# The first group of a one-core transformer block: o_proj and residual by halves of its sequences, the second group's x transposed behind the maximum

**Profile.** The page is one execution under the profiler, slowest core; times in us unless marked ns, Lnnn a source line. Parts: engine busy times, 40 slices in busy tenths (PEclk is TensorE's granted clock), DMA queues, the critical chain, the costliest instruction groups (busy, mean ns, idle before and its releaser), DMA issues.

```text
span 492.1 us, 12003 instructions
## 1 busy us (share of the span) xinstructions
PE 474.8 (97%) x4562; PEld 403.1 (82%) x4562; DVE 381.3 (77%) x807; ACT 243.7 (50%) x372; POOL 272.7 (55%) x189
## 2 busy tenths in 40 slices
PE   7899999999999999999999999999999999999992
PEld 4668678898879888898888988888888988889991
DVE  5889776578877889778877788777896798684767
ACT  3883755256452655437462654537453476413441
POOL 3268545644578443955458444764538545626573
PEclk9999999999999999999999999999999999999997
DMA  8473096202732054400934036310634015400113
GB/s 195 158 198 114 1 221 144 50 2 49 211 75 78 1 151 105 140 9 0 242 57 106 0 88 168 110 39 0 178 95 132 0 22 151 131 1 7 38 47 84
DMA packets 36045, 44.24 MB, mean 90 GB/s; under 512 B 3120, under 2 KB 31024, under 8 KB 36016
## 3 DMA queue, kind: packets, MB, share of 16 engines
q1 hardware_dynamic: 36016, 43.85, 34.6%
HBM read 35.18 MB, written 4.47 MB: 81 GB/s over the span
## 4 chain that ended last, share of the span: by engine, by line
PE 84%; DVE 8%; POOL 3%; ACT 3%; issue 2%; DVEq 0%; ACTq 0%; POOLq 0%
PE banks L724 31%; PE banks L743 17%; PE banks L489 8%; PE banks L595 5%; PE banks L524 5%; PE banks L672 5%; PE banks L636 3%; PE banks L641 3%; PE banks L583 2%; POOL gh L1726 1%; PE banks L560 1%; DVE smax L1294 1%; PE banks L695 1%; DVE act_t L1410 1%; DVE act_t L1414 1%
## 5 line engine op out<-in xcount | busy, mean ns | idle before, releaser
L724 PE MATMUL banks<-x2s,gh 128*128 128x512 f32 x672 | 167.5, 397 | 1.1 <-ACT x2s L1044 0.8
L724 PEld LDWEIGHTS banks<-x2s,gh 128*128 128x128 f32 x672 | 122.8, 188 | 28.4 <-issue 1.2
L1694 POOL TENSOR_TENSOR hs<-act_t,hs 128x512 fp32r<-128x512 f32 x56 | 71.9, 1284 | 132.1 <-ACT hs L1020 103.1
L743 PE MATMUL banks<-wout,hs 128*128 128x256 f32 x672 | 91.9, 286 | 0.5 <-POOL hs L1694 0.5
L743 PEld LDWEIGHTS banks<-wout,hs 128*128 128x128 f32 x672 | 85.4, 188 | 5.3 <-POOL hs L1694 0.7
L1020 ACT ACTIVATE hs<-act_t 128x512 fp32r<-128x512 f32 x56 | 35.4, 631 | 70.3 <-DVE act_t L1388 70.3
L1013 ACT ACTIVATE act_t<-banks 128x512 f32<-128x512 f32 x56 | 33.6, 600 | 67.2 <-PE banks L724 65.2
L1384 DVE SCALAR_TENSOR_TENSOR act_t<-act_t,banks 128x512 f32<-128x512 f32 x56 | 38.4, 686 | 29.7 <-ACT act_t L1013 29.2
L1311 DVE RECIPROCAL work_c<-banks 128x512 f32<-128x512 f32 x14 | 47.0, 3355 | 2.9 <-PE banks L636 2.9
L1388 DVE SCALAR_TENSOR_TENSOR act_t<-act_t,banks 128x512 f32<-128x512 f32 x56 | 38.5, 687 | 4.9 <-PE banks L724 0.6
L489 PE MATMUL banks<-xs,wqk 128*128 128x512 f32 x168 | 41.2, 394 | 0.7 <-ACT xs L949 0.7
(11 more groups left out here) (145 smaller groups left out, 771.9 us busy)
## 6 DMA issues: line engine op xcount, KB each, us to landing
xtok<-x_in SPq DMA_DIRECT2D x8, 512.0 KB, 5.1
work_c<-xn SPq DMA_DIRECT2D x16, 256.0 KB, 3.5
xres<-x_in SPq DMA_DIRECT2D x8, 512.0 KB, 6.9
row_aa<-rows_dram SPq DMA_DIRECT2D x16, 256.0 KB, 6.8
row_af<-rows_dram SPq DMA_DIRECT2D x16, 256.0 KB, 7.3
row_b<-rows_dram SPq DMA_DIRECT2D x16, 256.0 KB, 6.1
shift<-rows_dram SPq DMA_DIRECT2D x16, 256.0 KB, 6.0
y<-final SPq DMA_DIRECT2D x7, 512.0 KB, 3.2
```

The lines of the kernel that those rows point to most:

```text
L724: last = mm(banks[:, base + part, :], gh[:, a, k, w:w + P], x2s[:, b, k, :], start=(n == 0), stop=(n == 5))
L743: last = mm(banks[:, t // 2, D * (t % 2):D * (t % 2) + D], hs[:, c % 2, b, P * t:P * t + P], wout[:, a, c, :], start=(c == 0 and a == b an ...
L1694: tt(hs[:, c % 2, 1, :], act_t[:, c % 2, :], hs[:, c % 2, 0, :].bitcast(F32), ALU.subtract)\
```

**Old kernel.**

| what | value |
|---|---|
| measured time, median of 3 | 494.04 us |
| profiled execution, its own time | 493.85 us |
| its span in the trace | 492.1 us |
| TensorE busy | 474.8 us (97%) |
| VectorE, GpSimd, ScalarE busy | 381.3, 272.7, 243.7 us |
| granted TensorE clock, mean | 0.994 |
| TensorE busy in 30 to 40, 40 to 50, 50 to 60 us | 9.81, 9.86, 8.88 us |

**Reference program.**

```python
def ada(x, gw, bw):                       # t: conditions, one row per sequence
    return (t @ gw.T)[:, None] * x * rsqrt(mean(x * x) + 1e-6) + (t @ bw.T)[:, None]
xs = ada(x, attn_gamma_w, attn_beta_w)
q, k, v = (heads(xs @ W.T) for W in (W_q, W_k, W_v))
x = x + (t @ attn_alpha_w.T)[:, None] * (merge(softmax(0.25 * q @ k.T) @ v) @ W_o.T)
xs = ada(x, ffn_gamma_w, ffn_beta_w)
x = x + (t @ ffn_alpha_w.T)[:, None] * ((silu(xs @ gate_w.T) * (xs @ hidden_w.T)) @ out_w.T + out_b)
out = (x - mean(x)) * rsqrt(var(x) + 1e-5) * lnw + lnb + tanh(t @ lin_w.T + lin_b)[:, None]
out = out * lnw + lnb
```

**Patch.** The four quarters of the first attention are ordered by halves of the sequences: first both halves of the heads for sequences 0 to 3, then for 4 to 7. Reciprocals, products, the cuts of o, o_proj, residual and the sums of squares follow by halves of the sequences, in other PSUM banks. The second x is transposed right behind the last scores for the maximum, and VectorE scales it ahead of the first reciprocal. Half of the second k (one of two column blocks) is put amid o_proj, the other half behind it, then all four tiles of v; q moves behind the transposes of x2. Weight chunk 5 is cut high by VectorE, the other chunks' cuts and two loads change places, and the dummies go from 5, 10 and 5 to 2, 0 and 4.

```diff
-WARM_LOADS, WARM_LAST_MAX, WARM_MAX, WARM_OUTPUT, WARM_NORM = 3, 2, 5, 10, 5
+WARM_LOADS, WARM_LAST_MAX, WARM_MAX, WARM_NORM = 3, 2, 2, 4
 BLOCKS = 2 * CH
 LAG = 3
 V_EARLY = 3
 ZEROED = 1
 HALF = TOK // 2
-FIRST_O = (6, 1)
+FIRST_DEN, FIRST_O, FIRST_PROJ = (7, 4), (6, 5), 0
+FIRST_ORDER = tuple((h, part) for part in range(2) for h in range(2))
+CUT_ON_DVE = (5,)
...
-            return (4, 6, 4, 2)[n] if later(g) else 4 - 2 * (n % 2)
+            return (4, 6, 4, 2)[n] if later(g) else 2 - 2 * (n // 2)
 
         def quarter(part):
 
             return slice(HALF * part, HALF * part + HALF)
 
+        def bank_of_proj(g):
+
+            return 6 if later(g) else FIRST_PROJ
+
         def bank_of_q(g):
 
-            return 4 if rowed(g) else 0
+            return 4 if later(g) else 0
 
         def bank_of_v(g):
 
-            return 2 if later(g) else 6
+            if not later(g):
+                return 6
+            return 2 if rowed(g) else 0
+
+        def bank_of_k(g):
+
+            return 4 if rowed(g) or not later(g) else 2
...
-            move_v(0)
             load_stage(5)
             load_stage(6)
             sp.wait_ge(setup_dve, SETUP_ALPHAS)
             sp.dma_start(rows_dram[:, 0:R_SHIFT, :], rows[:, 0:R_SHIFT, :]).then_inc(rows_stored, 16)
-            load_res(0)
+            move_v(0)
             sp.wait_ge(rows_stored, 16)
             load_aa(0)
+            load_res(0)
...
-                    pe.wait_ge(p_ready, 3)
+                    pe.wait_ge(k_ready, 4)
...
-                    pe.wait_ge(p_ready, 4)
+                    pe.wait_ge(x2_steps, X2)
                 project_v(base, range(V_EARLY if later(g) else TT))
+                if not rowed(g) and later(g):
+                    project_v(base, range(V_EARLY, TT))
...
+            def first_scores(m):
+
+                h, part = FIRST_ORDER[m]
+                n = 2 * h + part
+                if m == 0:
                     pe.wait_ge(selectors_ready, 1)
                     wait_for_scores(0)
-                elif n >= 2:
-                    pe.wait_ge(p_ready, n - 1)
+                elif m >= 2:
+                    pe.wait_ge(p_ready, m - 1)
...
+            def first_sums(m):
+
+                h, part = FIRST_ORDER[m]
+                pe.wait_ge(p_ready, m + 1)
+                if part:
+                    pe.wait_ge(recip_first, h + 1)
                 elif h:
-                    pe.wait_ge(recip_first, 1)
+                    pe.wait_ge(xn_beta, 1)
                 for j in range(J):
-                    last = mm(banks[32 * j:32 * j + 32, 0 if part else 7, quarter(part)], cst[:, C_BLK:C_BLK + 32],
-                              pt[:, 4 * part:4 * part + 4, j, :], start=True, stop=True)
+                    last = mm(banks[32 * j:32 * j + 32, FIRST_DEN[h], quarter(part)], cst[:, C_BLK:C_BLK + 32],
+                              pt[:, 4 * h:4 * h + 4, j, :], start=True, stop=True)
                 last.then_inc(den_mm if part else den_first, 1)
...
-            def first_values(h, part):
-
-                if h == 0:
+            def first_values(m):
+
+                h, part = FIRST_ORDER[m]
+                if m == 0:
                     pe.wait_ge(v_ready, 4)
-                for b in range(4 * part, 4 * part + 4):
+                if part:
+                    pe.wait_ge(o_steps, h + 1)
+                for b in range(4):
+                    n = 4 * part + b
                     for j in range(J):
-                        last = mm(banks[32 * j:32 * j + 32, FIRST_O[h], L * b:L * b + L], vblk[:, b, J * h + j],
-                                  pt[:, b, j, :], start=True, stop=True)
+                        last = mm(banks[32 * j:32 * j + 32, FIRST_O[h], L * n:L * n + L], vblk[:, n, J * h + j],
+                                  pt[:, 4 * h + b, j, :], start=True, stop=True)
                 last.then_inc(o_mm if part else o_first, 1)
...
+                    for half, hi, lo in ((0, o_hi_first, o_lo_first), (1, o_hi, o_lo)):
+                        pe.wait_ge(hi, 2)
+                        tile(2 * half, range(4))
+                        tile(2 * half + 1, range(4))
+                        if not half:
+                            pe.wait_ge(xs_hi, 2)
+                            project_qk(1, 1, bank_of_k(1), k_mm, (0,))
+                        pe.wait_ge(lo, 2)
+                        tile(2 * half, range(4, 6))
+                        tile(2 * half + 1, range(4, 6)).then_inc(op_mm, 1)
+                    return
...
-            def second_kq():
-
-                pe.wait_ge(xs_hi, 2)
-                for low in range(2):
-                    for which, base, done in ((1, 4, k_mm), (0, bank_of_q(1), q_mm)):
-                        for m in range(G):
-                            c = D * which + P * m
-                            for n in ((4, 5) if low else range(4)):
-                                k, a, b = passes[n]
-                                if b and which:
-                                    pe.wait_ge(xs_lo, 2)
-                                last = mm(banks[:, base + m, :], wqk[:, a, k, c:c + P], xs[:, b, k, :],
-                                          start=(n == 0), stop=(n == 5))
-                        if low:
-                            last.then_inc(done, 1)
-
             def head(g):
 
                 if rowed(g):
                     k_proj(g)
                 else:
-                    second_kq()
+                    project_qk(g, 1, bank_of_k(g), k_mm, (1,))
                 v_proj(g)
+                if not rowed(g):
+                    pe.wait_ge(x2_stats, TT)
+                    warm_up(wqk[:, 0, 0], WARM_NORM, 7)
                 transpose_x2(g - 1)
                 if rowed(g):
                     ffn_out(g - 2, CH - 1)
-                    q_proj(g)
-                else:
-                    pe.wait_ge(k_ready, 4 * g + 4)
-                    warm_up(wqk[:, 0, 0], WARM_NORM, 5)
+                q_proj(g)
 
             def first():
 
@@ -823,23 +833,23 @@
                 pe.wait_ge(v_out, 1)
                 warm_up(wqk[:, 0, 0], WARM_LAST_MAX, 7)
                 scores_for_max(0, 3)
+                transpose_x(1)
                 warm_up(wqk[:, 0, 0], WARM_MAX, 7)
                 pe.wait_ge(max_ready, 4)
                 pe.wait_ge(identb_ready, 2)
                 transpose_max(0)
                 first_scores(0)
                 first_scores(1)
-                first_sums(0, 0)
-                first_values(0, 0)
-                first_sums(0, 1)
+                first_sums(0)
+                first_values(0)
+                first_sums(1)
                 first_scores(2)
-                first_values(0, 1)
+                first_values(1)
                 first_scores(3)
-                for part in range(2):
-                    first_sums(1, part)
-                    first_values(1, part)
-                transpose_x(1)
-                warm_up(wqk[:, 0, 0], WARM_OUTPUT, 2)
+                first_sums(2)
+                first_values(2)
+                first_sums(3)
+                first_values(3)
                 o_proj(0)
...
+            def keep_v_second():
+
+                act.wait_ge(v_mm, 3)
+                nc.scalar.activation(v_kept[:, :], banks[:, bank_of_v(1):bank_of_v(1) + 2, :]
+                                     .rearrange("p k n -> p (k n)"), ACT.Copy).then_inc(v_out, 2)
...
+            def first_exp(m):
+
+                h, part = FIRST_ORDER[m]
+                act.wait_ge(st_mm, m + 1)
+                if part:
+                    act.wait_ge(o_first, h + 1)
+                exp_of(bank_of_st(0, 2 * h + part), 4 * h)
...
+            def first_o_split(m):
+
+                h, part = FIRST_ORDER[m]
+                act.wait_ge(o_steps, m + 1)
+                nc.scalar.activation(os_[:, 0, h, quarter(part)], work_c[:, 1, quarter(h)], ACT.Copy)\
+                    .then_inc(o_hi if part else o_hi_first, 1)
...
+                cut_hi(2)
                 pair_k(0, range(2))
+                cut_hi(3)
                 pair_q(0)
                 keep_v(0)
-                par_k()
+                par_k(0)
                 act.wait_ge(zeroed, ZEROED)
                 place_v_kept(0)
-                cut_hi(2)
+                cut_hi(4)
                 place_v_swapped(0)
-                exp(0, 0)
-                exp(0, 1)
-                cut_hi(3)
-                cut_hi(4)
-                exp(0, 2)
-                exp(0, 3)
-                o_split(0, 0)
-                cut_hi(5)
-                o_split(0, 1)
+                first_exp(0)
+                first_exp(1)
+                xs_split(1)
+                first_exp(2)
                 cut_hi(6)
+                first_exp(3)
+                for m in range(4):
+                    first_o_split(m)
                 cut_hi(7)
-                xs_split(1)
...
-            def first_normalise(h):
-
-                if h == 0:
+            def first_reciprocal(m):
+
```

(151 more changed lines are left out.)

29 lines of the change are left out of this document (7 added, 22 removed).

**After the run.** About level: a run takes 0.37% less time than it did.

The changed kernel takes 492.33 us, the median of 20 runs from 491.17 to 494.82; the kernel before took 494.10 us in 20 runs beside it. The ratio is 0.9963 with a 95% interval from 0.9953 to 0.9973: 1.8 us faster, where 2.9 us were forecast. The profiled execution took 492.63 us, with a span of 490.8 us for 492.1.

The account below looks back on a forecast made before the run. A chain of waits through GpSimd, TensorE and VectorE bounds the way to the first gate product, TensorE each group behind it. The gate starts near 52.4 us for 55.32, 2.9 us earlier and kept, giving 491.1 us, range 489.3 to 493.0.

Parts of the forecast that it names:

- 2.9 us were forecast: At the first group's gate product: start near 52.4 us for 55.32, 2.9 us earlier.
- q into the 2.65 us in which x2 is shifted and cut behind its transposes: Ahead of the gate product: q, half of 5.65 us, lies in the 2.65 us of beta and split, not ahead of transposes.
- The scaling of the second x (2.7 us of VectorE) off the place behind the last product.: On VectorE: 2.7 us of scaling move from behind the first group's last product to ahead of the reciprocals, in partly waiting time.
- The last product at about 40.9 us and the residual "right there" at 41.: On VectorE: the first group's last product ends at about 40.9 us; residual and norm start right there.
- The last product's own sum (40.3, or 40.9 with GpSimd's cuts).: On VectorE: 28.0 + 2.8 + 1.1 + four reciprocals of 1.7 + four half products of 0.4, about 40.3 us; cuts make it 40.9.
- The chunk's copy on VectorE: Ahead of the reciprocals: one weight copy moved to VectorE takes 1.1 us, if as long as on ScalarE.
- The wait for GpSimd's cuts: At the last product: GpSimd's reordered cuts, 2.4 us each, make its second half wait to about 40.9 us.
- "Residual and norm, 8.3 us": On VectorE behind the last product: residual and norm take 8.3 us, so x2 is scaled at 49.3 us for 51.62.
- the last transpose 0.3 us behind the scaling: On TensorE: with x2 scaled at 49.3 us, the last transpose ends near 49.6 us.
- "Behind it TensorE bounds each group, so this should be kept.": Behind the gate product: TensorE bounds each group, so the gate's 2.9 us earlier start should be kept.
- the missing rest of v: In the first main step on TensorE: v work moved away was filler for a feed chain; its absence gives little.
- The named way to a slower kernel, TensorE's clock behind missing dummies.: Between 32 and 41 us: TensorE waits, clock halves, o_proj, k and v take about 4 us more, near 495.0 us; slower 0.05.

**Why the prediction was right in direction and mostly in kind, and where it lost more than a third.**

The forecast was 491.1 us with a range of 489.3 to 493.0; the kernel takes 492.33 us for 494.10, ratio 0.9963 (0.9953 to 0.9973).

- **Main cause of the gain: q and VectorE's scaling no longer stand between the first group's attention and its gate product.** From the first group's scores to its gate product the trace shows 27.50 us before and 25.57 us after. The forecast put q into the 2.65 us in which x2 is shifted and cut behind its transposes. It lies there: the transposes end at 51.01 and q at 53.77. With q put back ahead of the transposes (and two dummies behind them for the four ahead), five of ten runs took 494.3 to 494.7 us and the median was 495.37 us, a ratio of 1.0013 to the kernel before (0.9992 to 1.0035): the gain is gone. Part of the loss is TensorE's clock, which fell to half behind a wait of 1.63 us, so that the gate product's twelve matmuls took 4.82 us for 3.45; up to their start, q's place was worth 1.8 us (25.82 us from scores to gate, against 24.04 us with q behind the transposes, both without the gap told of below). The order by halves of the sequences, k's place and the missing dummies were not tried alone, so their shares are not known.
- **The scaling of the second x (2.7 us of VectorE) off the place behind the last product.** Right. With four products of the same form put back there the kernel took 495.54 us. Part of that is TensorE's clock, which fell to half behind a wait of 2.63 us; with ten dummies in that wait the median was 494.72 us, a run at full clock took 493.50 us, and its stretch from scores to gate was 2.0 to 2.3 us longer than without the products. This price and that of q overlap and can't be added.
- **The last product at about 40.9 us and the residual "right there" at 41.** This is the step that failed: the product ended at 41.3 and the residual started at 42.44 us. The forecast put nothing between the two and took TensorE to run the values, o_proj and the half of k amid it without a break; the residual waited 1.11 us for o_proj, since TensorE had stood still for 1.49 us inside a run of 32 value matmuls. The cause is a late instruction fetch: the 16 KB packet with the block of instructions that begins at that matmul started 4.1 us behind the first matmul of the block before, among the loads of row_aa, the residual x and two weight chunks. The change had moved three of these into this time: row_aa is issued at 25.6 us for 32.9, the chunks at 27.7 and 33.9 us for 34.3 and 41.0. Before the change the packet of the same place started 1.0 us behind, and there was no gap. With the residual x and the chunks held until the second exponential, the packet started 0.83 us behind, the gap was gone, and scores to gate took 24.04 us. That is 3.46 us less than before the change; an estimate with the changed kernel's scores, 0.2 us later, gives 3.25 us at the gate, even more than the 2.9 us of the forecast. In time the gap's price is not shown: that kernel's median was 492.19 us in five runs.
- **The last product's own sum (40.3, or 40.9 with GpSimd's cuts).** That 41.3 lies near it is partly luck. The chunk's copy on VectorE was oversized, 0.69 us for 1.1. The wait for GpSimd's cuts did not come: they were done when the reciprocals were. In their place VectorE waited 0.96 and 0.93 us for TensorE's sums, which the forecast had at nothing; without the gap it waited 0.98 us once, and the product ended 12.2 us behind the first scores, where the forecast had 12.9.
- **"Residual and norm, 8.3 us", and the last transpose 0.3 us behind the scaling.** The first took 7.75 us (42.44 to 50.19), mainly as the first sum of squares took 0.42 us for 1.27. The second took 0.82 us (50.19 to 51.01): v could start only behind the second half's residual and ran to 49.20, and four dummies kept TensorE to 50.14, when most of x2 was scaled.
- **"Behind it TensorE bounds each group, so this should be kept."** Nearly: 1.7 us at the gate (53.60 for 55.32) were 1.3 us in the span (490.8 for 492.1 us). In place of the missing rest of v TensorE waited 0.39 us for VectorE, as the forecast had it: a filler. At 74 to 79 us GpSimd's addition to x2, now earlier, ran beside VectorE's rsqrt steps; three of them took 1.13, 2.32 and 1.83 us for 0.17, and TensorE waited 0.37 us. With the addition held, the trace won 0.4 us back; the median, 492.38 us, did not show it.
- **The named way to a slower kernel, TensorE's clock behind missing dummies.** It did not come in the profiled execution, whose granted clock was 1.00 in every window from 12 to 100 us. It does lie near: with all loads held until the first exponential it was 0.5 from 41.1 to 44.5 us behind a gap of 2.21 us, and with the four extra products from 48.6 to 52.0 us behind a wait of 2.63 us.

By the section "Instruction fetch mechanics" of the Trainium skill's page "Runtime: NRT & Kernel Launch", instructions come in blocks of 16 KiB, 256 instructions each, and the sequencer fetches the next block over its own DMA queue while it executes the current one. The traces agree: the packets are 16,384 bytes on a queue (q8) that no data uses, and the gap lay at the same instruction in all five profiles that had one. The same page of the Trainium skill calls the crossing of a boundary "mostly hidden"; here it was hidden when the packet started 2.6 us or less behind the first matmul of the block before, and not when it started 2.9 to 4.6 us behind it.

**What to carry to other kernels.**

Where a stage is a chain over four engines, ask which work of the next stage fits into the chain's gaps and which stands on the engine that the chain needs: moving q behind the transposes and moving the scaling ahead of the reciprocals were worth about 2 us each here, though not 4 us together. Loads that are moved into a stage of dense small matmuls can delay the instruction fetch; look for an idle time put down to "issue" in the midst of a loop without waits, and try to shift the loads by a few us, but not so far that their consumer waits. An idle engine also invites the lower clock, so an experiment that leaves TensorE idle should be priced with and without dummies.

**What the runs showed of the hardware that was not expected.**

- The packet with TensorE's next instructions started 0.6 to 1.0 us behind the first matmul of the current block with no data in flight or when the loads were at their end, and 2.6 to 4.6 us behind it with loads in flight. Behind a gap TensorE resumed 1.3 to 1.5 us after the packet's end (36.62 to 38.07 in the changed kernel, 38.79 to 40.19 with all loads held until the first exponential). 127 small matmuls with their weight loads used up a block in some 5 us.
- The granted clock was 0.5 from 41.1 to 44.5 us behind a gap of 2.21 us, from 48.6 to 52.0 us behind a wait of 2.63 us, from 49.6 to 53.0 us behind a wait of 1.99 us, and from 56.8 to 60.2 us behind a wait of 1.63 us. It also fell at 13.3 or near 26 us in some executions of kernels whose program is the same up to there, and this spread, about 1 to 2 us, is wider than the effect of some edits: medians of five to ten runs hid differences that the same stretch of two traces showed.
- VectorE's steps on 128x8 elements, 0.17 us alone, took 1.13 to 2.32 us beside GpSimd's operations of 1.3 to 2.4 us. The Trainium skill's page "SBUF — State Buffer", section "SBUF: two separate sides", says that a VectorE operation with two SBUF inputs and a GpSimd operation that reads SBUF take turns on a shared pair of ports, each for a whole instruction. The trace agrees: the step that took 2.32 us ran from 74.38 to 76.70 us, beside GpSimd's addition from 74.29 to 76.67 us.
